# Attention block, kernel for 32 sequences: the first three periods in their own order, and a new order of the first products of every period

**Trace summary.** How to read it: one execution, slowest core, us unless ns; L and a number is a source line. 1 busy time by engine, 2 the same in 40 slices (tenths; PEclk the granted TensorE clock), 3 DMA queues, 4 the chain that set the end, 5 groups by cost and what they waited for, 6 DMA issues and landing times.

```text
span 880.7 us, 20860 instructions
## 1 busy us (share of the span) xinstructions
PE 845.0 (96%) x7044; PEld 759.9 (86%) x7044; DVE 685.8 (78%) x1546; ACT 573.9 (65%) x1261; POOL 646.0 (73%) x1009
## 2 busy tenths in 40 slices
PE   7779999999999999999999999999999999998985
PEld 4558998999899899999899999989889999897884
DVE  4558877887888788787877877888778788887756
ACT  4526677767667766766677667766776676676541
POOL 9124587777777877777778777877877777777775
PEclk9669999999999999999999999999999999999997
DMA  8413334342333443323334342233343423333001
GB/s 226 87 40 61 65 74 84 74 84 67 67 67 74 79 84 74 78 66 64 77 70 84 73 85 71 64 67 76 76 85 73 84 66 70 66 74 62 16 1 37
DMA packets 57682, 63.64 MB, mean 72 GB/s; under 512 B 8036, under 2 KB 45030, under 8 KB 57575
## 3 DMA queue, kind: packets, MB, share of 16 engines
q1 hardware_dynamic: 56870, 61.51, 33.7%
q10 hardware_dynamic: 704, 0.79, 0.7%
HBM read 15.87 MB, written 8.39 MB: 28 GB/s over the span
## 4 chain that ended last, share of the span: by engine, by line
PE 90%; DVE 3%; DMA 2%; issue 1%; ACT 1%; SPq 1%; POOL 1%; POOLq 0%; ACTq 0%; DVEq 0%
PE X L463 20%; PE X L545 20%; PE X L335 18%; PE S L561 7%; PE X L577 7%; PE S L479 7%; PE X L377 4%; PE S L335 3%; PE S L377 2%; PE X L393 1%; DMA k_stack<-k_hi 1%; SPq L303 1%; PE X L491 1%; PE S L508 1%; DMA q_stack<-maxT_lo 1%
## 5 line engine op out<-in xcount | busy, mean ns | idle before, releaser
L1358 POOL TENSOR_TENSOR a_lo<-act_f,a_hi 128x512 fp32r<-128x512 f32 x124 | 160.3, 1293 | 21.4 <-ACT a_hi L727 17.8
L1004 DVE TENSOR_REDUCE neg_max<-S 128x8 f32<-128x960 f32 x128 | 143.9, 1148 | 38.6 <-PE S L479 38.6
L897 ACT ACTIVATE probs_all<-S 120x512 f32<-120x512 f32 x256 | 138.0, 600 | 38.3 <-PE S L561 34.6
L463 PE MATMUL X<-hT_lo,w_hi 128*128 128x256 f32 x512 | 152.4, 298 | 0.8 <-DVE S L1043 0.8
L545 PE MATMUL X<-w_lo,a_hi 128*128 128x256 f32 x512 | 149.7, 292 | 1.7 <-POOL a_lo L1358 1.6
L545 PE MATMUL X<-w_hi,a_lo 128*128 128x256 f32 x512 | 144.1, 281 | 0.0
L463 PE MATMUL X<-hT_hi,w_hi 128*128 128x256 f32 x512 | 143.9, 281 | 0.0
L545 PE MATMUL X<-w_hi,a_hi 128*128 128x256 f32 x512 | 143.6, 280 | 0.0
L463 PE MATMUL X<-hT_hi,w_lo 128*128 128x256 f32 x512 | 143.4, 280 | 0.0
L733 ACT ACTIVATE late<-X 128x512 f32<-128x512 f32 x128 | 75.8, 592 | 90.0 <-PE X L463 86.5
L1012 DVE SCALAR_TENSOR_TENSOR act_f<-late,X 128x512 f32<-128x512 f32 x128 | 87.1, 681 | 30.6 <-ACT late L733 30.3
(11 more groups left out here) (171 smaller groups left out, 2327.4 us busy)
## 6 DMA issues: line engine op xcount, KB each, us to landing
q_stack<-q_hi SPq DMA_DIRECT2D x62, 256.0 KB, 5.6
xs<-in_x_dram SPq DMA_DIRECT2D x32, 256.0 KB, 2.8
q_stack<-q_lo SPq DMA_DIRECT2D x31, 256.0 KB, 6.9
out_dram<-x_tiles SPq DMA_DIRECT2D x31, 256.0 KB, 2.2
k_stack<-k_hi SPq DMA_DIRECT2D x128, 60.0 KB, 2.5
cs<-in_ctx_dram SPq DMA_DIRECT2D x32, 120.0 KB, 2.2
k_stack<-k_lo SPq DMA_DIRECT2D x64, 60.0 KB, 2.5
act_f<-in_L_xattn_W_dram SPq DMA_DIRECT2D x1, 1024.0 KB, 5.1
```

The source lines that it names most:

```text
L463: last = nc.tensor.matmul(o, (w1_hi, w1_lo)[s][:, c, m * P:(m + 1) * P], (hT_hi, hT_lo)[v][:, c], start=(n == 0), stop=(n == len(parts) - 1))
L897: nc.scalar.activation(probs[:, 2 * p:2 * p + 2], S[0:LK, t_bank(p)].rearrange("k (h q) -> k h q", h=2), ACT.Exp).then_inc(probs_set, 1)
L1004: V.tensor_reduce(neg_max[:, :, t].rearrange("p (a m) -> p m a", a=2)[:, pairs], S[:].rearrange("p b n -> p (b n)").rearrange("p (m n) -> ...
L1358: G.tensor_tensor(a_lo[:, u], act_f[:, u], a_hi[:, u].bitcast(F32), ALU.subtract).then_inc(a_split, 1)
```

**Old kernel.**

| what | before |
|---|---|
| time, median of 3 runs | 882.88 us (882.37 to 884.66) |
| the profiled execution's own time | 882.51 us |
| span of that execution in the trace | 880.7 us |
| TensorE busy | 845.0 us (96%) |
| TensorE weight load busy | 759.9 us (86%) |
| VectorE busy | 685.8 us (78%) |
| ScalarE busy | 573.9 us (65%) |
| GpSimd busy | 646.0 us (73%) |
| chain that ended last | TensorE 90%, VectorE 3%, DMA 2% |

**Reference program.**

```python
# first layer: softmax attention, 16 heads of 16, then the feed-forward part
q = layer_norm(x) @ Wq + bq;  k = ctx @ Wk + bk;  v = ctx @ Wv + bv     # D = 256, FF = 1024
x = x + softmax(q k^T / 4) v @ Wo + bo
x = x + silu(layer_norm(x) @ W1 + b1) @ W2 + b2
# second layer: linear attention
Q_phi, K_phi = elu(x), elu(ctx)
KV = K_phi^T @ ctx;  Z = 1 / (Q_phi @ sum(K_phi) + 1e-6)
x = layer_norm(x + (Q_phi @ KV) * Z)
```

**Patch.** The first three periods (f is sequence 0, 1 and 2) get a list of their own on TensorE, ScalarE and VectorE; they no longer run through the general list. On SyncE, while there is no d, the copies of the keys are queued after the maxima, the loads and the queries, not ahead of them. In the general list, TensorE does half of the first up block between the context columns and the query columns, the key/value projection ahead of the mixed product, and the linear attention after the first half of the second up block. The mixed product is written to bank S2 and no longer to the upper half of X1. On ScalarE the copies of keys and values stand ahead of the high part of the mixed product, on VectorE the first `hidden` ahead of its low part.

```diff
             def mixing(e, b):
                 pe.wait_ge(qpT_split, done(e))
                 pe.wait_ge(kp_split, done(e))
-                split_mm(X[0:LK, 1, LQ:2 * LQ], ...
+                if b is not None:
+                    pe.wait_ge(probs_set, done(b, PAIRS))
+                else:
+                    pe.wait_ge(x3_set, number(e))
+                split_mm(S[0:LK, 2, 0:LQ], ...
...
# SyncE
-                if f is not None:
+                early = d is None
+                if f is not None and not early:
                     copy_keys()
...
                 if f is not None and not is_first(f):
                     copy_queries()
+                if f is not None and early:
+                    copy_keys()
...
# TensorE, the general list
                 elif f is not None:
+                    up(0, [0])
                     if e is not None:
                         q_phi_columns(e, a)
-                    up(0)
-                    if e is not None:
-                        mixing(e)
+                    up(0, [1])
                     project_kv(f, a, b)
                     if e is not None:
-                        linear_attention(e, b)
+                        mixing(e, b)
                     k_columns(f, a, e)
                     up(1, [0])
+                    if e is not None:
+                        linear_attention(e, b)
                 if a is not None:
                     scores(a, b, e, 0, 0)
                 up(1, [1])
...
# TensorE, the second and the third period
+                if in_period(1, f):
+                    context_columns(f, a, d, e)
+                    project_kv(f, a, b)
+                    k_columns(f, a, e)
+                    pe.wait_ge(w1_set, 1)
+                    scores(a, b, e, 0, 0)
+                    scores(a, b, e, 0, 1)
+                    scores(a, b, e, 1, 0)
+                    x_columns(f)
+                    scores(a, b, e, 1, 1)
+                    max_columns(a)
+                    project_q(f)
+                    spread_bo(f, 0)
+                    spread_bo(f, 1)
+                    for p in range(PAIRS):
+                        scores_T(a, b, p)
+                    for G in range(H // 4):
+                        attend(a, d, f, G)
+                    return
+                if in_period(2, f):
+                    context_columns(f, a, d, e)
+                    scores(a, b, e, 0, 0)
+                    scores(a, b, e, 0, 1)
+                    x_columns(f)
+                    scores(a, b, e, 1, 0)
+                    scores(a, b, e, 1, 1)
+                    project_o(b, f, e)
+                    max_columns(a)
+                    project_kv(f, a, b)
+                    project_q(f)
+                    for p in (0, 1, 2):
+                        scores_T(a, b, p)
+                    hidden_columns(b, a)
+                    k_columns(f, a, e)
+                    for p in (4, 5, 6, 3):
+                        scores_T(a, b, p)
+                    scores_T(a, b, 7, freed=7)
+                    for G, after in ((0, 2), (2, 5), (1, 7), (3, 8)):
+                        attend(a, d, f, G, after)
+                    return
...
# VectorE, the second and the third period
+                if in_period(1, f):
+                    context_low()
+                    w1_tilted()
+                    w2_low()
+                    for t in range(QT):
+                        maxima(a, t, 0)
+                        maxima(a, t, 1)
+                    key_low()
+                    maxima_low()
...
+                if in_period(2, f):
+                    attention_rows(b, 0)
+                    attention_rows(b, 1)
+                    context_low()
+                    denominators(b)
+                    attention_out(b)
+                    keys_elu()
+                    for t in range(QT):
+                        maxima(a, t, 0)
+                        maxima(a, t, 1)
+                    x_low()
+                    residual_in()
+                    maxima_low()
...
```

More of the change, by code:

```diff
@@ L650, in period @@
                 up(2)
[L651 to L654, removed]
+                if f is not None:
+                    x_columns(f)
                 up(3)
@@ L753, in period, with context_high, key_value_rows @@
                     return
+                def context_high():
+                    act.wait_ge(cT_ps, done(f))
+                    wait(act, kv_rows_ps, number(f))
+                    nc.scalar.copy(cT_hi[:], X[:, 0, 0:KD * LK].rearrange("p (k q) -> p k q", k=KD)).then_inc(cT_hid, 1)
+                def key_value_rows():
+                    act.wait_ge(kv_rows_ps, done(f))
+                    wait(act, k_ps, number(f))
+                    nc.scalar.copy(k_rows[:], X[0:LK, 3, 0:D]).then_inc(k_copied, 1)
+                    wait(act, pv_ps, 2 * (number(f) - 1))
+                    for i in range(2):
+                        last = nc.scalar.copy(
+                            v_aug[:, f.slot].rearrange("k (i u c) w -> k i c u w", i=2, u=2)[:, i, :, :, 0:DH],
+                            X[0:LK, 3, D + i * P:D + (i + 1) * P].rearrange("k (c u e) -> k c u e", c=4, u=2))
+                    last.then_inc(v_copied, 1)
@@ new lines, in key_high, with query_high @@
+                def key_high():
+                    act.wait_ge(k_ps, done(f))
+                    wait(act, k_stacked, 16 * K_DMAS * number(f))
+                    if is_first(f):
+                        act.wait_ge(bk_loaded, BK_COUNT)
+                    for g_ in range(KD):
+                        nc.scalar.activation(k_hi[:, g_], X[:, k_bank(f), g_ * LK:(g_ + 1) * LK], ACT.Identity,
+                                             bias=cols[:, 1, g_:g_ + 1]).then_inc(k_hid, 1)
+                def query_high():
+                    act.wait_ge(q_ps, done(f))
+                    wait(act, q_stacked, 16 * Q_DMAS * number(f))
+                    columns_hi(q_hi, 1).then_inc(q_hid, 1)
@@ new lines, in maxima_high, with normalise_hidden, hidden_columns_high @@
+                def maxima_high():
+                    act.wait_ge(maxT_ps, done(a))
+                    wait(act, max_stacked, 16 * 2 * number(a))
+                    nc.scalar.copy(maxT_hi[:], S[0:H * QT, 0, 0:P]).then_inc(maxT_hid, 1)
+                def normalise_hidden():
+                    act.wait_ge(shift2, done(b))
+                    wait(act, hT_ps, number(b))
+                    normalise(1, hn, x1).then_inc(hn_set, 1)
+                def hidden_columns_high():
+                    act.wait_ge(hT_ps, done(b))
+                    wait(act, f1_ps, NU * number(b))
+                    nc.scalar.copy(hT_hi[:], S[:, 1].rearrange("p (k q) -> p k q", k=KD)).then_inc(hT_hid, 1)
@@ new lines, in exponential, with x_high, normalise_x @@
+                def exponential(n, p):
+                    act.wait_ge(st_ps, done(a, PAIRS, n + 1))
+                    nc.scalar.activation(probs[:, 2 * p:2 * p + 2], S[0:LK, t_bank(p)].rearrange("k (h q) -> k h q", h=2),
+                                         ACT.Exp).then_inc(probs_set, 1)
+                def x_high():
+                    act.wait_ge(xT_ps, done(f))
+                    wait(act, q_ps, number(f))
+                    columns_hi(xT_hi, 1).then_inc(xT_hid, 1)
+                def normalise_x():
+                    act.wait_ge(shift1, done(f))
+                    wait(act, xT_ps, number(f))
+                    normalise(0, xn, xs[:, f.slot]).then_inc(xn_set, 1)
@@ L778, in mixed_high @@
                     wait(act, la_ps, QT * number(e))
-                    nc.scalar.copy(mix_hi[:], X[0:LK, 1, LQ:2 * LQ]).then_inc(mix_hid, 1)
+                    nc.scalar.copy(mix_hi[:], S[0:LK, 2, 0:LQ]).then_inc(mix_hid, 1)
+                if in_period(0, f):
+                    context_high()
+                    normalise_x()
+                    x_high()
+                    act.wait_ge(wq_set, 1)
+                    nc.scalar.copy(wq_hi[:], wq_raw[:]).then_inc(wq_hid, 1)
+                    spread_dense()
+                    key_value_rows()
+                    query_high()
+                    key_high()
+                    act.wait_ge(q_split, done(f))
+                    for part, src in enumerate((q_hi, q_hi, q_lo)):
+                        act.dma_start(q_stack[32 * part:32 * part + 32, f.slot].bitcast(F32), src[:].bitcast(F32)
+                                      ).then_inc(q_stacked, 16)
+                    keys_exp()
+                    wo_high()
+                    w2_high()
+                    return
+                if in_period(1, f):
+                    context_high()
+                    normalise_x()
+                    key_value_rows()
+                    w1_high()
+                    key_high()
+                    keys_exp()
+                    x_high()
+                    maxima_high()
+                    query_high()
+                    act.wait_ge(dense_set, 1)
```

(121 more changed lines are left out.)

138 lines of the change are left out of this document (65 added, 73 removed).

**Predicted.** TensorE was taken to set the pace in full periods, busy 96% of the span. From 882.9 us, 7.5 saved in the first periods and 5 added over 28 periods gave 880.4 us, range 874 to 887.

**Effect.** New time over old: 1.010, so slower.

The changed kernel takes 891.77 us (median of 4 runs, 890.93 to 893.38) against 883.11 us for the kernel before in the same comparison: ratio 1.010, 95% interval 1.0081 to 1.012. It is slower by about 8.7 us.

A forecast was written before the change was run, and what follows sets the result against it.

The forecast's parts named there:

- 7.5 us saved in the first periods: Second and third period, written out: about 2.5 us saved in the second and 5 us in the third.
- three waits of the second and third period: TensorE waits 2.99 us for maxima copies (second period), 2.22 for VectorE's transposes and 2.68 for last maxima (third): 7.9 together.
- the 5 us for the third period: Third period: about 5 us saved, with maxima unshared on VectorE and scores no longer behind the key/value projection.
- 0.2 us more a full period: General list, full periods: net about +0.2 us a period, +5 us over 28.
- a new wait of the second half of the scores: General list: linear attention's result must leave S2 and S3 first, some 1.45 us against 1.15 of TensorE work: 0.3 us.
- two covered waits: General list: 0.19 us waiting for query rows after the context columns, and the mixed product starting about 0.14 us late.
- the extra switch: General list on TensorE: one more switch between transposes and products, costing about 0.08 us.
- The other side: Key/value copies ahead of the mixed product's on ScalarE delay linear attention: 0.4 us a full period, 887 us; slower had 0.23.
- had allowed 0.15: General list: linear attention only one half up block behind the key columns, so its low part may be 0.15 us late.

**Why the prediction was wrong.**

The forecast was 880.4 us, on the border between faster and no change; the measured time is 891.8 us, 1.0% slower. The change has two losses of like size, and each is shown by a kernel that takes out one of them. With the general list of before put back, and the new first periods kept, the kernel took 885.98 us against 882.2 for the kernel before, a ratio of 1.0048 where the whole change has 1.0100: the general list costs about 4.6 us. With the general list kept, and in the second period the key copies ahead of the load of x and the output bias spread ahead of the query projection, it took 886.82 us against 883.01, a ratio of 1.0042: the start's late copies, with what hangs on them, cost about 5 us. Together that is about 1 us more than the whole loss, which the intervals of the ratios (some 0.15% each way) allow; a kernel with both taken out was not run.

**The step that failed: 7.5 us saved in the first periods.** The forecast counted three waits of the second and third period, 7.9 us together (for the copies of the maxima, for VectorE's transposes and for the last maxima), and took it that shorter work on VectorE and another order of the copies would remove nearly all of them; the 5 us for the third period are even a little more than its two waits, 4.9 us. The waits did go, and the first periods became 4.4 us longer: the second took 27.20 us and no longer 25.29, the third 27.41 and no longer 24.66. Queueing the keys last was counted as a gain only, because the maxima no longer stand behind them; what the copies behind the maxima would wait for was not asked. The load of x waits for its buffer, which GpSimd frees once it has the output bias. The change moved the products that make this bias from the gaps between the scores (where TensorE now waits 0.40 and 1.25 us) behind the query projection: the bias is copied at 41.80 us and not at 35.48. So SyncE's queue stands on the load until 44.75, and keys that were ready at 35.0 are issued at 47.24. The first scores of the third period wait 7.41 us for them and start at 56.49, not 52.65.

The runs show the whole chain, not only its last wait. With the keys alone moved ahead of the load, the scores waited 6.29 us for the queries (890.06 us); with the bias alone moved, 4.53 us for the keys (890.05 us); with keys and bias early but the load of x put behind the queries, VectorE waited 6.55 us for x and the scores 8.06 us for VectorE (892.54 us). Only keys early, bias early and so the load early (at 41.62) together brought the start of the fourth period back to 71.14 us (71.68 before the change).

**What there was of the 5 us in the third period.** From its first scores to the transposed scores the third period takes 10.52 us (56.49 to 67.01) and no longer 13.02 (52.65 to 65.67), and the wait of 2.68 us for the last maxima is gone. How much of the 2.5 us the maxima in one run saved is not shown: the key/value projection (1.47 us) has moved into this stretch and the hidden columns (0.71 us) out of it, and the output and query projections, which ran at steps of 0.21 us a product, now run at 0.12 for two thirds of the one and all of the other. From there to the period's end it takes 9.06 us instead of 6.01. Before, the eight exponentials ran in one piece; now they begin late behind the normalised hidden rows (ScalarE at 66.75), are parted by two copies, and the transposed scores wait 0.71 us for the hidden columns and 1.22 us for an exponential. The 32 attention products behind them take 3.09 us at a granted clock of 0.58, where they took 2.11 at 1.00. The gain was given back within the period.

**The second period.** The maxima's copies come no longer behind the keys, but the transposed scores still start later, at 41.69 and not 39.68: the query projection waits 1.25 us for its input, the bias products stand behind it, and it runs at steps of 0.21 us a product where it ran at 0.12. The granted clock between 35 and 40 us is 0.50 (1.2 GHz) in this trace and was 1.00 (2.4 GHz). In both it had been 0.50 from 25 to 30; between 30 and 35 us TensorE was busy 3.32 us in this trace, with a wait for the maxima, and 4.95 us before the change.

**The general list was right in kind.** The forecast had 0.2 us more a full period, 5 us in all (28 times 0.2 would be 5.6): a new wait of the second half of the scores for ScalarE's scaling of the linear attention, against two covered waits. Measured are 0.13 us a period, 3.5 us over 27, and 1.2 us in the last periods, where the general list runs too. The new wait is there: the scores start 0.44 us after the product ahead of them, not 0.12, and take 0.10 us more. Moving the linear attention alone in the kernel before brings the same wait, 5.9 us in 29 waits, and another one for the key rows (914.91 us). The covered waits, with the extra switch taken off, must then have been worth some 0.40 us a period where the forecast had 0.25, so the loss is smaller. When half an up block was put into the wait, it vanished, but VectorE's maxima came later and the columns of the maxima waited 0.65 us a period (898.80 us).

**The other side, as it was named,** had the linear attention held up by the key and value copies, 0.4 us a period and 887 us. That did not happen: it starts 0.13 us after the up product ahead of it, the usual step, and only its second product comes 0.11 us late, where the forecast itself had allowed 0.15. The forecast named the right side for the general list and missed the start altogether; its range ended at 887.

**What to carry to other kernels.**

A queue that issues in order is a resource like an engine: before a copy is moved in it, ask what each entry ahead of it waits for, and follow that wait to its source. Work that sits in waits for another engine is free only there; moved elsewhere it can cost its own time, and that of what waits for it. And when one wait is covered, look for the next limit before the gain is counted: in four of the seven runs here a wait was removed or shifted and another one took its place.

**What the runs showed that was not expected.**

Copies inside the chip crowd each other. The DMA issues of the kernel before between 33 and 52 us, then of the changed kernel between 43 and 58 us (issue, engine, count, KB each, median us to landing):

```profile
k_stack<-k_hi SPq DMA_DIRECT2D x3, 60.0 KB, 2.5
```

```profile
k_stack<-k_hi SPq DMA_DIRECT2D x4, 60.0 KB, 6.6
```

The same key copy lands after 6.6 us instead of 2.5 when it is issued right behind the queries: 768 KB of queries and 360 KB of keys then keep the 16 DMA engines over 90% busy for some 8 us, at about 130 GB/s once the load of x ahead of them has landed. Where the keys were issued ahead of load and queries, they landed after 2.5 us again. The Trainium skill, page "DMA: Bandwidth & Descriptors", section "Queues, rings and completion order", says that each DMA engine consumes the descriptors of a ring in order, and that a later one may still finish its write before an earlier one. The trace agrees with the first and shows no case of the second: of the ten copies issued from 44.75 to 50.53, each landed behind the one issued ahead of it, the load of x at 48.1, the low part of the queries at 54.2, the last keys at 56.4. In the run with the load of x behind the queries, the load landed 6.8 us after its issue (45.11 to 51.90), where 2.8 us is the median.

A move of one product of 0.7 us, with nothing added, cost 32 us (882.57 to 914.91): 1.2 us in each full period, from a copy of 0.3 us that it had covered and a scaling of 0.84 us that it came too close to.

The clock moved between the first periods. The 32 attention products of a period take 2.11 us at a granted clock of 1.00 and 3.58 at 0.50. In the kernel before, the second period had the low clock there and the third the high one; in the changed kernel with keys and bias early it was the other way round. So about 1.5 us of a difference between two such periods can be the clock's by these products alone (an estimate from these rows), and how the 5 us of the start divide between the waits and the clock is open.
